# Constants filled inside the first phase, first loads at once, GpSimd's weight splits after its first self sums

**Profiler page.** How to read it: one execution, slowest core, us unless ns; L and a number is a source line. 1 busy time by engine, 2 the same in 40 slices (tenths; PEclk the granted TensorE clock), 3 DMA queues, 4 the chain that set the end, 5 groups by cost and what they waited for, 6 DMA issues and landing times. The chain is left out here.

```text
span 3145.1 us, 80999 instructions
## 1 busy us (share of the span) xinstructions
PE 3042.2 (97%) x27200; PEld 2786.6 (89%) x27200; DVE 2433.4 (77%) x5046; ACT 1643.6 (52%) x5686; POOL 1068.4 (34%) x1097
## 2 busy tenths in 40 slices
PE   7999999997999999999999999999999979999998
PEld 6999999986999999999988999999999869999997
DVE  6888888885877887788877777777777657887876
ACT  5777777773333333333333333333333338888887
POOL 2333333322344444344443222222222224444443
PEclk9999999998999999999999999999999989999999
DMA  4111111102011011111111111111111111111110
GB/s 145 43 41 46 42 40 46 42 27 93 29 38 40 31 37 38 40 35 33 39 42 63 50 50 50 50 50 50 50 50 45 41 38 54 52 48 52 52 53 32
DMA packets 145230, 149.21 MB, mean 47 GB/s; under 512 B 9744, under 2 KB 142736, under 8 KB 145168
## 3 DMA queue, kind: packets, MB, share of 16 engines
q1 hardware_dynamic: 145168, 148.42, 14.8%
HBM read 98.05 MB, written 50.33 MB: 47 GB/s over the span
## 5 line engine op out<-in xcount | busy, mean ns | idle before, releaser
L818 ACT ACTIVATE l_probs<-l_s,l_s_shift 128x128 f32<-128x128 f32 x1536 | 593.5, 397 | 4.5 <-DVE l_s_shift L970 4.4
L825 ACT ACTIVATE l_probsT<-l_back 128x512 f32<-128x512 f32 x384 | 216.6, 599 | 171.7 <-PE l_back L662 171.7
L818 ACT ACTIVATION_READ_ACCUMULATOR l_probs<-l_s,l_s_shift 128x1 f32 x1536 | 300.9, 196 | 0.0
L111 PE MATMUL second_ring<-graph_weight_hi,second_hT_hi 128*128 128x384 f32 x768 | 282.5, 368 | 0.3 <-DVE second_hT_lo L1588 0.3
L111 PE MATMUL first_ring<-graph_weight_hi,first_hT_hi 128*128 128x384 f32 x768 | 267.0, 348 | 8.5 <-DVE first_hr L1643 8.0
L961 DVE TENSOR_TENSOR l_s<-l_SO,l_bias 128x1536 f32<-128x1536 f32 x128 | 225.0, 1758 | 53.9 <-PE l_SO L653 42.0
L113 PE MATMUL second_ring<-graph_weight_hi,second_hT_lo 128*128 128x384 f32 x768 | 258.2, 336 | 0.0
L113 PE MATMUL first_ring<-graph_weight_hi,first_hT_lo 128*128 128x384 f32 x768 | 258.1, 336 | 0.0
L112 PE MATMUL second_ring<-graph_weight_lo,second_hT_hi 128*128 128x384 f32 x768 | 257.8, 336 | 0.0
L112 PE MATMUL first_ring<-graph_weight_lo,first_hT_hi 128*128 128x384 f32 x768 | 257.7, 336 | 0.0
L1785 POOL TENSOR_SCALAR second_t<-second_t 128x768 f32<-128x768 f32 x63 | 174.9, 2776 | 237.7 <-DVE second_t L1735 237.7
(11 more groups left out here) (222 smaller groups left out, 9483.0 us busy)
## 6 DMA issues: line engine op xcount, KB each, us to landing
x_mid<-x SPq DMA_DIRECT2D x96, 384.0 KB, 2.5
x<-x_mid SPq DMA_DIRECT2D x96, 384.0 KB, 3.2
x<-in_x SPq DMA_DIRECT2D x32, 384.0 KB, 3.2
out<-x SPq DMA_DIRECT2D x32, 384.0 KB, 2.5
l_adj<-in_adj SPq DMA_DIRECT2D x64, 128.0 KB, 2.8
first_adj<-in_adj SPq DMA_DIRECT2D x64, 128.0 KB, 2.3
second_adj<-in_adj SPq DMA_DIRECT2D x64, 128.0 KB, 2.1
first_adjT<-in_adjT SPq DMA_DIRECT2D x32, 128.0 KB, 2.5
```

Of the source, the lines that this page charges most:

```text
L111: nc.tensor.matmul(out, lh, rh, start=c == 0, stop=False)
L818: ins = nc.scalar.activation(probs[:, g, r, c, :], s[:, g, r, c, :], ACT.Exp, bias=s_shift[:, g, r, c:c + 1], accum_out=s_sum[:, g, c, r:r ...
L825: nc.scalar.activation(probsT[:, g, c].rearrange("p r k -> p (r k)"), back[slot][:, :], ACT.Copy).then_inc(back_free[slot].sem, 1)
```

**Timings so far.**

| what | value |
|---|---|
| median of 3 runs | 3145.13 us (3144.74 to 3147.26) |
| the profiled execution, its own time | 3147.3 us |
| its span in the trace | 3145.1 us |
| busy PE, DVE, ACT, POOL | 97%, 77%, 52%, 34% of the span |
| transfers | 149.21 MB, mean 47 GB/s |

**Task.**

```python
h = jnp.maximum(_layernorm(x, axis=-1), 0.0)
x = x + attention0(h, adj)      # 12 heads of 32, scores + 2*adj, softmax, Wo
h = jnp.maximum(_layernorm(x, axis=-1), 0.0)
x = x + digcn(h, adj)           # twice: hl, hs, hr = h@wl.T+bl, h@ws.T+bs, h@wr.T+br
                                #   ctx = (attn*upper)@hl + diag(attn)*hs + (attn*lower)@hr
                                #   h = relu(layernorm(ctx)*g + beta)
h = jnp.maximum(_layernorm(x, axis=-1), 0.0)
x = x + gated(h, adj)           # twice: scores by left and right weights, lin, layernorm, relu
h = jnp.maximum(_layernorm(x, axis=-1), 0.0)
x = x + attention3(h, adj)      # masked softmax with beta*adj
```

**Change tried.** The separate block is gone. SyncE issues the first two pairs of x, the four weights and two pairs of adj without waiting and raises the semaphores behind them. GpSimd fills the constants at the start of the attention phase's own block; TensorE and ScalarE wait there until they are filled, and ScalarE loads its table there. In the second phase GpSimd's weight splits move behind the first pair's self bias and self sums.

```diff
     def load(self, sp, norm, k, parity):
...
         sp.wait_ge(norm.ready.sem, at(norm.ready, k - 1, 0))
         sp.sem_inc(self.core.unwatched.sem, 1)
+        self.fetch(sp, k, parity)
+
+    def fetch(self, sp, k, parity):
         sp.dma_start(self.pair(k), ...).then_inc(self.loaded[parity].sem, 16)
 
     def start(self, sp, norm):
         if not self.core.x_ahead:
-            self.load(sp, norm, 0, 0)
+            self.fetch(sp, 0, 0)
             self.core.weights.load(sp, 0)
-            self.load(sp, norm, 1, 1)
+            self.fetch(sp, 1, 1)
...
+def fill_constants(nc, core, pool):
+    filled = core.filled
+    nc.gpsimd.memset(core.ident[:, :], 0.0).then_inc(filled.sem, 1)
...
+    pool.wait_ge(filled.sem, filled.base + 5)
+    nc.gpsimd.affine_select(out=core.ident[:, :], ...).then_inc(filled.sem, 1)
...
+def wait_filled(core, engine):
+    engine.wait_ge(core.filled.sem, core.filled.base + 8)
...
-            core.signals.raise_fresh(sp)
             x.start(sp, norm)
             for k in range(2):
-                load_adj(k, k)
+                fetch_adj(k, k)
+            core.signals.raise_fresh(sp)
...
+            if is_first:
+                wait_filled(core, pe)
             transpose_h(0)
...
+            if is_first:
+                nc.scalar.preload_act_table_set("natural_log_exp_and_others")
+                wait_filled(core, act)
             splits.act_high(act, 0, 1)
...
+            if is_first:
+                fill_constants(nc, core, pool)
             pool.sem_inc(norm.centred.sem, G)
...
-            splits1.pool_low(pool)
             constants1.wait(pool)
             A1.pool_self(pool, 0)
+            splits1.pool_low(pool)
             cycle_1(0, False)
...
-        filled = core.signals.once("constants_filled", 5)
-        with nc.Block() as block:
...
+        core.filled = core.signals.once("constants_filled", 8)
         attention_phase(nc, core, True)
```

More of the change, by code:

```diff
@@ L429, in cycles @@
         yield last, last % 2
+def fill_constants(nc, core, pool):
+    filled = core.filled
+    nc.gpsimd.memset(core.ident[:, :], 0.0).then_inc(filled.sem, 1)
+    nc.gpsimd.memset(core.triangles[:, :, :], 1.0).then_inc(filled.sem, 1)
+    nc.gpsimd.memset(core.ln_eps[:, :], LN_EPS).then_inc(filled.sem, 1)
+    nc.gpsimd.memset(core.eps_l1[:, :], 1e-12).then_inc(filled.sem, 1)
+    nc.gpsimd.memset(core.eps_l2[:, :], 1e-18).then_inc(filled.sem, 1)
+    pool.wait_ge(filled.sem, filled.base + 5)
+    nc.gpsimd.affine_select(out=core.ident[:, :], in_=core.ident[:, :], compare_op=ALU.not_equal, fill=1.0,
+                            base=0, pattern=[[-1, P]], channel_multiplier=1).then_inc(filled.sem, 1)
+    nc.gpsimd.affine_select(out=core.triangles[:, 0, :], in_=core.triangles[:, 0, :],
+                            compare_op=ALU.is_gt, fill=0.0, base=0, pattern=[[-1, P]],
+                            channel_multiplier=1).then_inc(filled.sem, 1)
+    nc.gpsimd.affine_select(out=core.triangles[:, 1, :], in_=core.triangles[:, 1, :],
+                            compare_op=ALU.is_gt, fill=0.0, base=0, pattern=[[1, P]],
+                            channel_multiplier=-1).then_inc(filled.sem, 1)
+def wait_filled(core, engine):
+    engine.wait_ge(core.filled.sem, core.filled.base + 8)
 def attention_phase(nc, core, is_first):
@@ L554, in load_adj, with fetch_adj @@
                 sp.sem_inc(core.unwatched.sem, 1)
+                fetch_adj(k, parity)
+            def fetch_adj(k, parity):
                 sp.dma_start(adj[:, parity, :, :],
```

**Estimate beforehand.** TensorE was taken to bound the kernel (97% busy), so gains come only where it stands still: 3145.1 - 3.5 (start) - 5 (second phase, after give-back) = 3136.6 us, range 3131.5 to 3142.5.

**Outcome.** About level: a run takes 0.33% less time than it did.

The changed kernel takes 3136.59 us (median of 7 runs, 3133.79 to 3138.04); the kernel before, run beside it, takes 3146.85 us (7 runs, 3144.74 to 3147.67). The ratio is 0.9967, with an interval of 0.9955 to 0.9978: about 10 us faster. The profiled execution has a span of 3136.1 us.

What follows compares the result with a forecast made beforehand.

Steps and rivals of the forecast that it cites:

- The start: Kernel start: without the separate block loads go out 3.9 us earlier, raising delays about a microsecond; 3.5 us off the path.
- The second phase: Where the second phase begins: TensorE resumes some 6.7 us earlier and keeps its clock, worth 1.7 more; 8.4 us.
- The give-back: Second phase, after the new order: late subtractions and later loads give back 3.4 us of 8.4, leaving 5 us.
- The wait: Second layer's first transposes: could come at 755 and wait about 2 us for the subtractions or for VectorE held again.
- The late loads: Second phase, first full cycle: loads that wait for the splits start 10 us later, costing 1 to 2 us.

**Why the prediction was right, and where one step failed.**

The forecast was 3136.6 us and the measurement 3136.59, so range and direction held. That they meet to a hundredth is luck: the forecast took 8.5 us from 3145.1, the median of three runs, and the kernel before took 3146.85 beside the changed one, so the gain was 10.3 us. The terms did not all hold.

The main cause of the measured gain is that two idle stretches of TensorE were shortened, its wait at the start by 3.56 us and its wait at the beginning of the second phase from 7.95 to 0.80, and each is a gain by itself. With the new start alone the kernel took 3141.11 us, with the new order of GpSimd's work alone 3140.11, with both 3136.59, against 3146.7 to 3146.9 before. The two gains sum to 12.2 us where both together brought 10.3, which the intervals do not tell apart.

**The start, forecast at 3.5 us: held.** The prediction said that the loads would go out 3.9 us earlier and that the semaphore raising behind them would cost about one of these at VectorE while ScalarE got its weight in time. In the traces the first load moved from 4.80 to 0.83 us, VectorE's first statistics from 7.82 to 5.33 (1.5 us of the lead lost to the raising), TensorE's first matmul from 11.93 to 8.37, and at the seventh pair the kernel was 3.71 us ahead. How much of this stays hangs on the clock. With the semaphores raised ahead of the loads the first matmul came 1.8 us later, and still that kernel was 0.76 us further ahead at the seventh pair, because TensorE kept its clock behind a wait of 2.82 us where the changed kernel fell to half clock. And at the end of the first phase the changed kernel worked at half clock from 715 to 718 us where the kernel before kept the full one; its lead fell from 4.23 to 2.96 us there.

**The second phase, forecast at 8.4 us before anything is given back: held.** GpSimd's three subtractions used to hold VectorE's two-operand instructions (2.68 us for one that takes 0.28), and TensorE waited 7.95 us behind them and restarted at half clock. With the subtractions behind the first self sums the wait is 0.80 us and the clock stays at 1.00 behind it. With the subtractions left out altogether the gain across this place was 8.93 us. The Trainium skill (SBUF — State Buffer, section "Who interferes with whom") says that a VectorE instruction with two SBUF inputs contends with a GpSimd instruction that reads SBUF, and calls the ports that the two engines share an exclusive lock; the traces agree, since the held products took about as long as one subtraction (2.68 and 2.7 us), and 0.28 us once none ran.

**The give-back, forecast at 3.4 us: the step that failed.** The prediction said that TensorE would wait about 2 us more for the late subtractions, or for VectorE held again, and that the loads behind them, 10 us later, would cost 1 to 2 us in the first full cycle. The wait was right: 5.21 us in place of 3.18. VectorE ended it, with the normalised output of the first stage, and was late above all because a shift of 128 by 2 elements was held, 2.12 us in place of 0.17; the subtractions themselves were over 0.75 us before TensorE resumed. The late loads cost nothing that TensorE shows: VectorE waited 0.36 us for the third pair of x, TensorE's timeline has no wait from 764 to 800 us, and the lead over the old kernel was the same 7.3 us from the third pair of that phase to its last. In their place came a cost that the prediction did not name. Behind the wait of 5.21 us TensorE's granted clock fell to 0.50, the lower of its two levels (1.2 GHz of 2.4), for 754 to 757 us and was 0.70 on average until 761. With the subtractions left out the wait was 3.18 us, the clock stayed at 1.00, and the same stretch of work took 2.6 us less. Together 4.6 us were given back where 3.4 were forecast, so this place brought 4.3 us and not 5. The clock fell in all three traces that have the wait of 5.21 us; of the three with 3.18 us it fell in one, at a cost of 1.3 us, so a part of the 2.6 us can be chance.

The Trainium skill (TensorE: Matmul & The Clock Gate, section "What's actually happening") says that the throttled state is the default and that activity releases it. The trace agrees: the granted clock was 1.00 before that wait and 0.50 behind it.

**What the sum did not contain.** 1.5 us of gain arose in the third phase, which the change does not touch: there every second pair, with the turn of TensorE's loop, took 26.94 us in place of 27.05. The four kernels without the separate block all gained these 1.5 us there, and the one with the order alone, which has the block, 0.01. It made up for part of the clock's cost, and why it arises is open. The changed kernel's own runs spread over 4 us, so no term of this size can be read from the times alone; they are read from one trace of each kernel.

**What to carry to other kernels.**

Where GpSimd and VectorE both read two operands from SBUF, ask what VectorE must finish while a long GpSimd instruction runs: three small VectorE instructions were stretched from 0.73 us together to 7.85, and moving 8 us of GpSimd work behind the critical sums won 9 us at first. Moving it is not removing it: look what VectorE does in the new place, since 4.6 of the 9 us came back there. Count a longer wait of TensorE twice, once for itself (2.0 us here) and once for the clock at which it may restart (up to 2.6).

**What the runs showed of the hardware that was not expected.**

The same wait does not always cost the clock. Behind 2.82 us at the same instruction near 48 us TensorE restarted at 1.00 where the semaphores were raised ahead of the loads, and at 0.50 in the changed kernel. The kernel without the subtractions, which starts as the changed one does, ran that instruction in 0.86 us and not in 1.51, so the start's code does not decide it. Behind 3.18 us at the second stage's first transposes the kernel before kept 1.00 (757 to 768 us), while with the new start alone the stretch behind the same wait had 0.60 (759 to 762 us); that kernel lost 1.3 us of its lead there (5.19 to 3.87).

A VectorE instruction with a single tensor operand was held too: the shift of 128 by 2 elements, 2.12 us in place of 0.17. The Trainium skill (SBUF — State Buffer, section "Who interferes with whom") says that tensor_scalar can enter a mode that uses the pair of ports shared with GpSimd; the 2.12 us fit that, and in which mode the shift ran no run here shows. Where GpSimd cleared the low parts by memset in place of subtracting (722.81 to 725.87 us), VectorE's subtractions beside it were not held: two of them took 2.63 us, as in the changed kernel.

A loop that runs after 1700 us is shorter in the kernels without the separate block, which ends before 5 us: TensorE's longest idle time at the turn was 0.5 us with the block and 0.4 without, 1.5 us over the phase. Why is open; where the code lies was not tried.
